# Unread products and moved side work in the second dense attention of a four-layer kernel

## The diff under test

At tiles 9, 11, 13, 14 and 15 one product of a 128x128 block by 512 columns is added ahead of the scores, four at tile 12, and one at each of the first nine tiles of step 0. They go to the tile's own first bank and are overwritten by the scores. The side work of the second attention leaves its eighths k and goes to fixed tiles between 9 and 15 through `between`. For the first attention the order stays.

```diff
@@ norms
-                    if b and k in (1, 4):
-                        yield "xa", 2 * b + k // 4
-                    if b and k in (2, 5):
-                        yield "xt", 2 * b + k // 4
+                    if b and k in (1, 3):
+                        yield "xa", 2 * b + k // 3
@@ order
                                         yield "pv", p - 1, 3 + at // 2
+                                    yield from between(p, at)
                                 if k == 2 and p:
                                     yield "evac", p - 1
-                            if k == 3 and p:
+                            if first and k == 3 and p:
                                 yield "divide", p - 1
...
-                            yield from spread(p, k)
-                            if not first:
+                            if first:
+                                yield from spread(p, k)
+                            else:
                                 yield from norms(p, k)
@@ new
+                def between(p, at):
+
+                    b, i, cost = p // 8, p % 8, 0
+                    if at == 10 and p:
+                        yield "divide", p - 1
+                    if i == 0 and b and at in (11, 12, 14, 15):
+                        yield ("turn", "proj")[at > 13], b - 1, at - 14 if at > 13 else at - 11
+                        cost = 2
+                    if b + 1 < NB and i in (1, 2) and at in (9, 12):
+                        yield "qk", b + 1, i - 1, at // 12, 0
+                        yield "split", b + 1, i - 1, at // 12
+                        cost = 4
+                    if b + 1 < NB and i == 5 and at in (9, 12):
+                        yield "v", b + 1, at // 12
+                        cost = 4
+                    b = {0: 1, 7: 2, 15: 3}.get(p)
+                    if b and at in (9, 15):
+                        yield "xt", 2 * b + at // 15
+                        cost = 2
@@ pe_steps
+                    def unread(bk):
+                        ones = ident[:].bitcast(BF16)
+                        e.op.matmul(PS[:, bk, :].rearrange("p (a n) -> p a n", a=2), ones[:, 0:128],
+                                    ones.unsqueeze(1).broadcast_to([128, 2, 256]), start=True, stop=True)
@@ one, "tile", behind the waits for the bank and the rows
+                            at = 11 * ps + t
+                            for _ in range(4 if at == 12 else 1 if at in (9, 11, 13, 14, 15) or at < 9 and p == 0
+                                           else 0):
+                                unread(bk)
                             for x in range(nu):
```

## The program it belongs to

```python
x = (sequence - mean) / jnp.sqrt(var + EPS) * ln_gamma + ln_beta
q = _split_heads(x @ Wq.T + bq)
k = _split_heads(x @ Wk.T + bk)
v = _split_heads(x @ Wv.T + bv)
scores = jnp.einsum('bhqd,bhkd->bhqk', q, k) / scale
scores = jax.nn.sigmoid(scores - mu) * jnp.exp(scores)
scores = scores / jnp.sum(scores, axis=-1, keepdims=True)
out = jnp.einsum('bhqk,bhkd->bhqd', scores, v)
return out.transpose(0, 2, 1, 3).reshape(b, s, h * hd) @ Wo.T + bo
```

## Where the time went without the edit

| what | value |
|---|---|
| time, median of 3 (lowest, highest) | 3959.18 us (3956.35, 3963.55) |
| the profiled execution: its time, its span | 3955.51 us, 3953.4 us |
| busy share of the span: TensorE, VectorE, ScalarE | 83%, 67%, 63% |
| second attention's activations (L680): count, busy | 704, 931.5 us |
| the same: first and last start | 1093.9 us, 2146.7 us |
| idle of ScalarE ahead of them, ended by a score product / by the multiplication L831 | 74.5 us in 49 / 3.5 us in 12 |
| idle of L831 ahead of it, ended by L680 | 113.1 us |
| granted TensorE clock, windows of 30 us from 1460, 1490 and 1520 us | 0.83, 0.84, 0.84 |
| three score products of a tile, before and in the slow part of a step | 0.60 us, 1.03 us |
| eight products of a weighted sum, the same | 1.05 us, 1.90 us |
| distance between table loads, 31 from the first to the last | 31.69 to 31.78 us in 16 of them; 40.02, 37.10 and 37.60 us in the steps with turn and proj |

### One profiled run, no edit

The page is one execution under the profiler, slowest core; times in us unless marked ns, Lnnn a source line. Parts: engine busy times, 40 slices in busy tenths (PEclk is TensorE's granted clock), DMA queues, the critical chain, the costliest instruction groups (busy, mean ns, idle before and its releaser), DMA issues. The chain is left out here.

```text
span 3953.4 us, 53230 instructions
## 1 busy us (share of the span) xinstructions
PE 3285.9 (83%) x19900; PEld 1438.2 (36%) x19900; DVE 2653.6 (67%) x4256; ACT 2497.0 (63%) x4197; POOL 1411.1 (36%) x1418
## 2 busy tenths in 40 slices
PE   7999999999977777777777898889887999677776
PEld 4665222222211111111111566456654466323333
DVE  5236899999666656666566677467766423478887
ACT  2212777778889989899897676367643423325554
POOL 0530782010110120010000898189820443408886
PEclk9999999999978888888888999999998999888887
DMA  4121231110111000110000111011102021480001
GB/s 138 39 71 48 56 52 34 22 30 18 31 37 17 17 17 17 20 28 1 17 1 13 29 37 37 20 29 37 37 26 67 28 70 42 63 101 0 1 18 26
DMA packets 139703, 137.32 MB, mean 35 GB/s; under 512 B 41864, under 2 KB 104372, under 8 KB 139444
## 3 DMA queue, kind: packets, MB, share of 16 engines
q1 hardware_dynamic: 130420, 115.94, 13.5%
q0 software_dynamic: 8192, 16.79, 1.8%
q10 hardware_dynamic: 832, 1.18, 0.2%
HBM read 64.90 MB, written 33.82 MB: 25 GB/s over the span
## 5 line engine op out<-in xcount | busy, mean ns | idle before, releaser
L512 PE MATMUL PS<-t 50*128 50x512 bf16 (+2 forms) x3072 | 784.0, 429 | 288.1 <-ACT t L680 241.8
L680 ACT ACTIVATE t<-PS 128x1536 f32<-128x1536 f32 (+1 forms) x704 | 931.5, 1442 | 80.7 <-PE PS L512 74.5
L831 DVE TENSOR_TENSOR t<-t 128x1536 f32<-128x1536 f32 (+1 forms) x352 | 580.0, 1718 | 113.2 <-ACT t L680 113.1
L738 DVE TENSOR_REDUCE t<-PS 128x1 f32<-128x1024 f32 x512 | 603.0, 1219 | 46.2 <-PE PS L504 39.6
L660 ACT ACTIVATE t<-PS 128x512 f32<-128x512 f32 x1024 | 529.7, 607 | 128.8 <-PE PS L512 128.1
L597 PE MATMUL PS<-t 128*9 128x512 f32 x4096 | 574.9, 635 | 3.7 <-DVE t L831 1.5
L512 PEld LDWEIGHTS PS<-t 50*128 50x128 bf16 (+2 forms) x3072 | 156.2, 97 | 1063.2 <-ACT t L680 692.2
L1992 POOL TENSOR_TENSOR t<-t 128x512 f32<-128x512 f32 x128 | 159.9, 1270 | 561.9 <-ACT t L1854 560.5
L504 PE MATMUL PS<-t 48*128 48x512 bf16 x1024 | 339.7, 388 | 8.0 <-DVE t L738 5.4
L1312 POOL DMA_INDIRECT scr<-t x128 | 126.5, 988 | 300.4 <-DVE t L1303 137.1
L1881 ACT ACTIVATE t<-PS,t 128x128 f32<-128x128 f32 x512 | 179.9, 379 | 23.9 <-DVE t L1953 23.9
(11 more groups left out here) (382 smaller groups left out, 6155.4 us busy)
## 6 DMA issues: line engine op xcount, KB each, us to landing
t<-scr SPq DMA_DIRECT2D x384, 64.0 KB
t<-t SPq DMA_DIRECT2D x128, 128.0 KB, 2.3
scr<-t SPq DMA_DIRECT2D x96, 128.0 KB, 1.8
t<-t SPq DMA_DIRECT2D x16, 512.0 KB, 11.6
scr<-t SPq DMA_DIRECT2D x2, 2560.0 KB
t<-scr SPq DMA_DIRECT2D x16, 320.0 KB, 4.0
scr<-t SPq DMA_DIRECT2D x16, 320.0 KB, 2.7
t<-t SPq DMA_DIRECT2D x68, 32.0 KB, 2.0
```

Source lines behind the costliest of these rows:

```text
L512: return e.op.matmul(PS[:, bk, :], Kx[p // 4 % 2][lo:lo + rows, j, kb * 128:kb * 128 + 128], Qx[p // 4 % 2][lo:lo + rows, j, hf * 512:hf * ...
L680: e.op.activation(dst, PS[:, bk:bk + nu, :], ACT.Sigmoid if gated(p, ps) else ACT.Exp, scale=S8).then_inc(*(AC if ps else PW).up((what, *i)))
L738: e.op.tensor_reduce(MX[p % 2][:, side, qc:qc + 1], PS[:, b0:b0 + 2, :].rearrange("p a n -> p (a n)"), AX, ALU.max).then_inc(*DV.up(("max" ...
L831: e.op.tensor_tensor(o, o, SGM[(11 * p + t) % 3][:, 0:nu, :], ALU.mult).then_inc(*DG.up((p, t)))
```

## Measured

Run time went up by 0.55%.

The changed kernel took 3983.38 us (median of 4, 3972.93 to 3986.28) against 3960.73 us (median of 4, 3956.35 to 3963.55): slower, by a ratio of 1.0055 with a 95% interval of 1.0039 to 1.0070. The profiled execution took 3972.93 us, the lowest of the four, and its span is 3970.8 us, 17.4 above that of the kernel before.

The account below looks back on a forecast made before the run. The prediction took VectorE's eleven multiplications, with three buffers, to bound a step at 31.7 us. Savings of 3 us (turn and proj) and 10 us (other side work) sum to 13 us: 3946 us, between 3932 and 3961.

Parts of the forecast that it names:

- What bounds a step: Second attention: VectorE's 11 multiplications and three buffers keep a step at 31.7 us; the 39 us of score waits aren't saved.
- I expect them to hold the full clock in most steps: Unread products fill TensorE's gap behind each table load, so three score products take 0.60 us, not 1.03, in most steps.
- Side work saves 10 us in its new place: Projections, turned rows and values: 19 us from the lower clock, less some 9 us of VectorE read-outs, 10 us saved.
- Turn and proj save 3 us: Three steps with turn and proj, 19.6 us above 31.7 each in sum: shared bank still delays TensorE, 3 us saved.
- The unread products cost nothing: Products in TensorE's gap ahead of the scores: the 13 us sum holds no cost for them.
- strongest way to a slower kernel: Clock falls anyway; unread products push scores back about 0.5 us a step, giving 3968 us; slower had chance 0.11.

## Looking back

### Why the prediction was wrong

Forecast were 3946 us, a saving of 13; measured were 3983.38, a loss of 22.65 from 3960.73 us. The main cause: **in six steps the second half-projection was moved to tile 12, so that its split on GpSimd (four operations over 128x512) ran beside VectorE's multiplications, and each of the two slowed the other.** Four such operations took 9.2 us instead of 3.5, nine multiplications 17.31 us instead of 14.56, and as these multiplications set the step, the six steps, which had taken 31.69 to 34.74 us before (33.0 in the mean), took 35.38 to 36.96 us (36.6). With the split alone held back behind the last multiplication, the same work took 3952.55 us and these steps 32.62 us.

- **What bounds a step: right.** The prediction said that VectorE's eleven multiplications and their three buffers, not the lower clock, set a step at 31.70 us, and that waiting for scores would only turn into waiting for VectorE. With the unread products alone in the old order the granted clock rose from 0.84 to 0.91, a step without any wait for scores was still 31.70 us, and the kernel took 3966.83 us, 0.15% more than before. (The 1.69 us that the prediction gives for a multiplication is a little high; 1.67 us is the undisturbed distance from one to the next.)
- **"I expect them to hold the full clock in most steps": overstated.** In the changed kernel ScalarE still waited 1.10 to 1.23 us for scores in several ordinary steps, and the clock was 0.91, not near 1. It decided nothing.
- **Side work saves 10 us in its new place: the step that failed.** It priced each moved piece by its read-out on VectorE, 0.7 us, and by nothing else. For the values that was enough (three steps from 33.3 to 33.7 us down to 32.49, -3.2 us). For the projections it left out GpSimd, which takes up the split as soon as the read-out is done. They cost 21.6 us more than before. One such step, 36.96 us, is 5.3 above 31.7: about 2.75 from slower multiplications (17.31 - 14.56), 0.74 from the read-out, and 1.33 of waiting for scores behind them, where TensorE, slowed to ScalarE's pace, was at its lower clock again (three scores in 1.03 us, granted clock 0.78 over 1460 to 1490 us); the rest, about 0.4, I can't place. The numbers were in the trace of the kernel before: in two of the three batches one split ran there at 2.02 to 2.66 us for three of its operations, five multiplications took 10.25 us instead of 7.89, and these steps took 34.7 us. The prediction put the length of such steps down to the lower clock, but a part of it was this. Without the collision the moves do save: with the split held back the 31 distances sum to 9.9 us less than in the kernel before, where 13 were forecast.
- **Turn and proj save 3 us: not shown.** The two traces give 2.8 us, but unevenly (-3.8, +1.2, -0.2), and with the same places for this work the three steps took 3.1 us more than before once the projections were back at their old places, and 1.5 more without the unread products. The last of the three has the same work in the changed kernel and in the one with the projections back, and took 37.36 and 39.35 us. So the agreement is luck as far as these single traces tell.
- **The unread products cost nothing: missed by some 7 us.** The sum had no term for them. Alone they cost 7.3 us (by the interval 2.4 to 9.9), and the moves alone took 3975.14 us, 8.2 less than the moves with them. One part is step 0, 1.9 us longer, where ScalarE now waits 0.16 us for scores ahead of every second tile of the first pass; the rest stays open. It may lie behind the attention, where the traces of all kernels that have them are later, that of the changed one by 4.6 us. The forecast's strongest way to a slower kernel put the blame on these products at the lower clock, 3968 us; the loss came another way.

That GpSimd and VectorE get in each other's way here is what the Trainium skill states, in "SBUF — State Buffer", section "Who interferes with whom": a VectorE instruction with two SBUF inputs contends with a GpSimd instruction that reads SBUF. By the Trainium skill, "SBUF — State Buffer", section "Summary: rules for kernel authors", the one that is issued second waits until the first has finished. The traces agree in kind: the activations that follow the multiplications start 2.08 and 2.64 us apart where 1.67 is the undisturbed pace, that is 0.41 and 0.97 us more for casts of 0.61 and subtractions of 1.16 us, so part of each operation on GpSimd was added to VectorE's row. Once, in the kernel before, it went otherwise: one cast lasted 8.21 us, to the end of five multiplications, and not to the end of the first of them.

### What to carry to other kernels

When work is moved, follow all that it sets off: the engine that reads it out, and the one that picks the result up at once. A list of positions doesn't place an engine that only waits for its input; a wait on the end of the busy stretch does, and here turned 0.55% slower into 0.20% faster. And before a clock is bought with extra products, look for a second wait right behind the first: where two steps, one with both waits and one with the first alone, are equally long, the second bounds them.

### What was not expected of the hardware

- VectorE and GpSimd beside each other in SBUF: an operation on GpSimd takes 2.07 us for 0.61 (cast) and 2.55 for 1.16 (subtraction with two inputs), and VectorE's multiplication of 128x1536 pays 0.41 to 0.97 us on its 1.67, where the two take turns. In one step of the kernel before they didn't: a cast lasted 8.21 us and five multiplications 7.89, with no loss to VectorE. What decides between the two ways wasn't tried.
- In their traces all kernels with the 297 unread products are slower in the untouched stages behind the attention. From the last table load between passes to the end of the span it is 1,823.0 us before and 1,824.9 with the moves alone, but 1,827.6 with the whole change, 1,829.7 with the products alone, 1,828.1 with the later split and 1,828.2 with the projections back. One visible piece is a wait of ScalarE for TensorE's sequencer at the start of a stage, 21.8 us before and with 21.9 the same for the moves alone, but 23.6 to 24.3 with the products. These are single traces. Ahead of the attention, where all six kernels do the same work, they differ too, by up to 9.5 us (a table load of ScalarE ahead of the attention starts between 1082.85 and 1092.39 us), so the difference behind it is not shown to come from the products, and the cause stays open.
